# Row sums and ScalarE squares for the last layer norm, no biased copies, new orders

**Trace summary.** One profiled execution on the slowest core, in us unless ns is written; L12 is line 12 of the kernel. 1 busy time (PEld: TensorE's weight loads), 2 busy tenths in 40 slices (PEclk: granted clock), 3 DMA queues, 4 the chain that ended last, 5 costly groups with the idle time before them and its releaser, 6 DMA issues.

```text
span 234.8 us, 3272 instructions; the slowest of 8 cores (232.3 to 234.8 us)
## 1 busy us (share of the span) xinstructions
PE 222.0 (95%) x1106; PEld 165.5 (70%) x1106; DVE 166.5 (71%) x413; ACT 119.7 (51%) x264; POOL 66.7 (28%) x52
## 2 busy tenths in 40 slices
PE   7799999999899999999999999999999999999960
PEld 6487899889799999998796675475654854544320
DVE  0242986222867758668858797797998687999992
ACT  2555752221626230746862856657666557827342
POOL 0473400001700000120397006745660606050000
PEclk9999999999999999999999999999999999999995
DMA  5996390000000000000034000000000000001127
GB/s 95 368 304 213 43 328 6 3 0 0 6 0 0 0 3 3 0 1 0 3 61 163 0 0 4 0 0 1 0 0 3 1 0 0 0 0 49 45 53 216
DMA packets 6609, 11.56 MB, mean 49 GB/s; under 512 B 1216, under 2 KB 1856, under 8 KB 6592
## 3 DMA queue, kind: packets, MB, share of 16 engines
q1 hardware_dynamic: 6592, 11.35, 16.1%
HBM read 9.25 MB, written 2.10 MB: 48 GB/s over the span
## 4 chain that ended last, share of the span: by engine, by line
PE 69%; DVE 12%; issue 7%; POOL 5%; DMA 3%; ACT 3%; POOLq 1%; SPq 0%; DVEq 0%; ACTq 0%
PE bank_p L451 27%; PE bank_u L675 7%; PE bank_p L649 6%; PE bank_g L451 5%; DMA att<-in_w_l 3%; PE bank_g L675 3%; PE bank_g L459 3%; PE bank_g L458 3%; PE bank_u L451 2%; DVE att L1120 2%; DVE stats L1145 2%; PE bank_g L592 1%; PE bank_y L636 1%; POOL den_sum L1196 1%; POOL den_sum L1194 1%
## 5 line engine op out<-in xcount | busy, mean ns | idle before, releaser
L675 PE MATMUL bank_g<-att,y_out_late 128*128 128x512 f32 x64 | 28.8, 593 | 0.0
L675 PE MATMUL bank_u<-att,y_out 128*128 128x512 f32 x64 | 28.8, 593 | 0.0
L1221 POOL TENSOR_TENSOR x_l<-x,x_h 128x512 fp32r<-128x512 f32 x8 | 10.9, 1379 | 44.2 <-ACT x_h L894 44.2
L1120 DVE TENSOR_SCALAR att<-k_exp,ab 128x512 f32<-128x512 f32 x32 | 22.8, 769 | 0.5 <-issue 0.2
L1194 POOL TENSOR_TENSOR den_sum<-att 128x512 f32<-128x512 f32 x8 | 11.1, 1392 | 37.9 <-DVE att L1120 37.9
L675 PEld LDWEIGHTS bank_g<-att,y_out_late 128*128 128x128 f32 x64 | 11.9, 190 | 12.4 <-issue 11.5
L675 PEld LDWEIGHTS bank_u<-att,y_out 128*128 128x128 f32 x64 | 11.8, 190 | 11.7 <-issue 11.5
L451 PE MATMUL bank_p<-xt_h,wg_h 128*128 128x256 f32 x64 | 18.3, 285 | 0.0
L451 PE MATMUL bank_p<-xt_h,wg_l 128*128 128x256 f32 x64 | 18.2, 284 | 0.0
L451 PE MATMUL bank_p<-xt_l,wg_h 128*128 128x256 f32 x64 | 18.2, 284 | 0.0
L993 DVE SCALAR_TENSOR_TENSOR z_l<-z_h,bank_p 128x512 fp32r<-128x512 f32 x14 | 9.5, 684 | 12.2 <-ACT z_h L782 12.1
(11 more groups left out here) (213 smaller groups left out, 605.4 us busy)
## 6 DMA issues: line engine op xcount, KB each, us to landing
xt_in<-in_xt SPq DMA_DIRECT2D x4, 256.0 KB, 7.1
att<-in_w_l SPq DMA_DIRECT2D x4, 256.0 KB, 8.1
x<-in_w_o SPq DMA_DIRECT2D x4, 256.0 KB, 6.2
x<-in_w_v SPq DMA_DIRECT2D x4, 256.0 KB, 8.5
wg_stage<-in_w_g SPq DMA_DIRECT2D x4, 256.0 KB, 9.4
x<-in_xn SPq DMA_DIRECT2D x2, 512.0 KB, 6.1
x_late<-in_xn SPq DMA_DIRECT2D x2, 512.0 KB, 6.0
out<-x SPq DMA_DIRECT2D x4, 256.0 KB, 3.0
```

The costliest lines, as they stand in the source:

```text
L675: mm = pe.matmul(b.t[:], y_out[pair][:, h, i, y_cols(layer, ot)], att[n][:, i, :], start=i == 0, stop=i == KD - 1)
L1120: nc.vector.tensor_scalar(att[n][:, i, :], k_exp[n][:], ab[:, pair, h, 0, i:i + 1], ab[:, pair, h, 1, i:i + 1], mult, vmax).then_inc(att_v ...
L1221: nc.gpsimd.tensor_tensor(x_l[pair][:, t, :], x_of(pair, layer)[:, t, :], f32(x_h[pair][:, t, :]), ALU.subtract).then_inc(x_lo.sem, 1)
```

**Starting point.**

| what | value |
| --- | --- |
| time, median of 3 runs | 238.45 us (238.32 to 238.66) |
| profiled execution: own time / span of the slowest core | 236.55 us / 234.8 us |
| spans of the 8 cores | 232.3 to 234.8 us |
| PE busy | 222.0 us (95%) |
| DVE busy | 166.5 us (71%) |
| ACT busy | 119.7 us (51%) |
| POOL busy | 66.7 us (28%) |
| granted TensorE clock, mean of a core | 0.987 to 0.991 |

**Reference program.**

```python
x = layernorm(x + L0(x, adj))     # two gated graph kernels from 512x512 projections, per graph
x = layernorm(x + L1(x, adj))     # relu(adj @ (x @ att.T) + bm[:, None]); att = softmax(leaky_relu(q + k))
x = layernorm(x + L2(x, adj))     # the same form, own wq, wk, bm
x = layernorm(x + L3(x, adj))     # x + adj.T @ x + bias3
# x: (32, 256, 512) fp32, layernorm over the last axis (512), eps 1e-5
# bm has one value for each of the 256 rows: a constant along the axis of the layernorm
```

**Patch.**

- L3's statistics: the addition of `bias3` also gives the row sum; VectorE makes minus the mean of it. ScalarE squares the centred row with an accumulated sum for each of the two tiles, and takes Ln and Exp of that. `bn_stats` and `bn_aggr` are gone in L3, and stay in the other layer norms.
- The biased copies (XB) are gone: VectorE adds the plain residual, without `bm`, which is constant along the axis of the layer norm that follows.
- `ORDERS` is new for PE, ACT, DVE and POOL.

```diff
+SUMMED_BY_ACT = {'L3'}
...
 # ORDERS["PE"], its last lines
-    ... U.1.1.0.0 QT.1.1.1 DEN.1.1.0 U.1.1.0.1 L3.0.0 U.1.1.1.0 DEN.1.1.1 U.1.1.1.1 L3.1.0 L3.0.1 L3.1.1
+    ... U.1.1.0.0 QT.1.1.1 L3.0.0 DEN.1.1.0 U.1.1.0.1 U.1.1.1.0 DEN.1.1.1 U.1.1.1.1 L3.0.1 L3.1.0 L3.1.1
 # ORDERS["ACT"], its last stages
-    ... DEN.1.1.1 L3.0.0 STA.1.1.0 NRM.1.1.0 L3N.0.0 STA.1.1.1 NRM.1.1.1 L3.1.0 L3N.1.0 L3.0.1 L3N.0.1 L3.1.1 L3N.1.1
+    ... L3.0.0 DH.1.1.1 NRM.0.1.1 L3N.0.0 DEN.1.1.1 STA.1.1.0 NRM.1.1.0 STA.1.1.1 NRM.1.1.1 L3.0.1 L3N.0.1 L3.1.0 L3N.1.0 L3.1.1 L3N.1.1
 # ORDERS["DVE"], its last stages
-    ... L3.0.0 DL.1.1.1 STA.1.1.0 L3N.0.0 NRM.1.1.0 RES.1.1.1 STA.1.1.1 L3.1.0 NRM.1.1.1 L3.0.1 L3N.1.0 L3N.0.1 L3.1.1 L3N.1.1
+    ... L3.0.0 AV.1.1.1.1 RES.1.1.0 NRM.0.1.1 DL.1.1.1 STA.1.1.0 NRM.1.1.0 RES.1.1.1 STA.1.1.1 L3.0.1 NRM.1.1.1 L3.1.0 L3N.0.0 L3N.0.1 L3.1.1 L3N.1.0 L3N.1.1
...
 # ScalarE
             def rstd_of(s, pair, key, h):
 
+                if key[0] in SUMMED_BY_ACT:
+                    act.wait_ge(neg_mean_known[s].sem, neg_mean_known[s].after(pair, key))
+                    x = x1[pair] if key[0] == "KV" else x2[pair] if key[0] == "L3" else x_after(pair, key[1])
+                    for j in range(NT):
+                        ins = nc.scalar.activation(squares[:, j, :], x[:, NT * h + j, :], ACT.Square,
+                                                   bias=neg_mean[:, pair, s, h, j:j + 1], accum_out=sq_sum[:, pair, s, h, j:j + 1])
+                    act_own.link(act, ins)
+                    act_own.link(act, nc.scalar.activation(log_var[:, pair, s, h, :], sq_sum[:, pair, s, h, :], ACT.Ln,
+                                                           bias=eps_col[:, 0:1], scale=1.0 / D))
+                    nc.scalar.activation(rstd[:, pair, s, h, :], log_var[:, pair, s, h, :], ACT.Exp, scale=-0.5).then_inc(rstd_known[s].sem, 1)
+                    return
...
-            def bias_residual(pair, layer, h):
-
-                s, stage = ((0, ("KVN", h)), (1, ("NRM", 0, h)))[layer]
-                for j in range(NT):
-                    done = (normed, normed_1)[j][s]
-                    act.wait_ge(done.sem, done.after(pair, stage))
-                    t = NT * h + j
-                    nc.scalar.activation(x_after(pair, layer)[:, t, :], x_of(pair, layer)[:, t, :], ACT.Identity,
-                                         bias=bm[:, layer, j:j + 1]).then_inc(x_biased.sem, 1)
...
 # VectorE
+            def minus_mean(pair, s, h):
+                nc.vector.tensor_scalar(neg_mean[:, pair, s, h, :], row_sum[:, pair, s, h, :], -1.0 / D, None,
+                                        mult).then_inc(neg_mean_known[s].sem, 1)
...
             def sta(pair, layer, h):
-                    dve.wait_ge(x_biased.sem, x_biased.after(pair, ("XB", layer, h), j + 1))
+                    if j:
+                        s, stage = ((0, ("KVN", h)), (1, ("NRM", 0, h)))[layer]
+                        dve.wait_ge(normed_1[s].sem, normed_1[s].after(pair, stage))
                     dve.wait_ge(b.free, b.read(pair, ("U", layer, h, 1)))
-                    nc.vector.scalar_tensor_tensor(t, u[att_set(pair, h)][:, j, :], neg_bm[:, layer, j:j + 1], t, vmax, add).then_inc(added.sem, 1)
+                    nc.vector.scalar_tensor_tensor(t, u[att_set(pair, h)][:, j, :], neg_bm[:, layer, j:j + 1],
+                                                   x_of(pair, layer)[:, NT * h + j, :], vmax, add).then_inc(added.sem, 1)
...
             def l3(pair, h):
-                    nc.vector.tensor_tensor(t, b.t[:], bias_bc[:], add).then_inc(b.free, 1)
+                    nc.vector.scalar_tensor_tensor(t, b.t[:], 1.0, bias_bc[:], mult, add,
+                                                   accum_out=row_sum[:, pair, 1, h, mt:mt + 1]).then_inc(b.free, 1)
                     dve.wait_ge(b.free, b.read(pair, ("L3", h)))
-                    ins = nc.vector.bn_stats(stats[:, pair, 1, h, mt, :], t)
-                dve_own.link(dve, ins)
-                dve_carrier()
-                for j in range(NT):
-                    ins = nc.vector.bn_aggr(mean_var[:, pair, 1, h, j, :], stats[:, pair, 1, h, j, :])
-                ins.then_inc(var_known[1].sem, 1)
-                dve.wait_ge(var_known[1].sem, var_known[1].after(pair, ("L3", h)))
-                nc.vector.tensor_scalar(neg_mean[:, pair, 1, h, :], mean_var[:, pair, 1, h, 1, 0:1], -1.0, None,
-                                        mult).then_inc(neg_mean_known[1].sem, 1)
+                minus_mean(pair, 1, h)
```

More of the change, by code:

```diff
@@ L24 @@
     "PE": """
[L25 to L33, removed]
+    ZL.0.0 ZL.0.1 WO.0.0 ZL.0.2 WO.0.1 ZL.0.3 GL.0.0 ZG.0.0 LT.0.0 ZG.0.1 V.0.0 V.0.1 V.0.2 V.0.3 ZG.0.2 ZG.0.3
@@ new lines @@
+    GL.0.1 GG.0.0 RB.0.0 LT.0.1 RB.0.1 HB.0.0 GG.0.1 ZL.1.0 WO.0.2 ZL.1.1 ZL.1.2 HB.0.1 ZL.1.3 KT.0.0 GL.1.0 GL.1.1
+    LT.1.0 KT.0.1 ZG.1.0 WO.0.3 LT.1.1 ZG.1.1 RB.1.0 KV.0.0 ZG.1.2 ZG.1.3 GG.1.0 GG.1.1 KV.0.1 HB.1.1 YA.0.0.0
+    YB.0.0.0 RB.1.1 HB.1.0 V.1.0 QK.0.0.0 V.1.1 V.1.2 QT.0.0.0 V.1.3 KT.1.0 YA.0.0.1 YB.0.0.1 KT.1.1 KV.1.0
+    U.0.0.0.0 QK.0.0.1 KV.1.1 DEN.0.0.0 U.0.0.0.1 YA.1.0.0 QT.0.0.1 YA.1.0.1 YB.1.0.0 YB.1.0.1 QK.1.0.0 U.0.0.1.0
+    QK.1.0.1 QT.1.0.0 U.0.0.1.1 DEN.0.0.1 U.1.0.0.0 QT.1.0.1 YA.0.1.0 YB.0.1.0 DEN.1.0.0 U.1.0.0.1 YA.0.1.1 YB.0.1.1
@@ L34 @@
+    QK.0.1.0 U.1.0.1.0 QK.0.1.1 QT.0.1.0 U.1.0.1.1 DEN.1.0.1 QT.0.1.1 U.0.1.0.0 DEN.0.1.0 YA.1.1.0 U.0.1.0.1
+    YA.1.1.1 YB.1.1.0 YB.1.1.1 QK.1.1.0 U.0.1.1.0 QT.1.1.0 QK.1.1.1 U.0.1.1.1 DEN.0.1.1 U.1.1.0.0 QT.1.1.1 L3.0.0
+    DEN.1.1.0 U.1.1.0.1 U.1.1.1.0 DEN.1.1.1 U.1.1.1.1 L3.0.1 L3.1.0 L3.1.1
     """,
     "ACT": """
-    XT.0.0 WL.0.0 XT.0.1 WL.0.1 WL.0.2 XT.0.2 WL.0.3 XT.0.3 WS.0.0 ZL.0.0 WS.0.1 WS.0.2 WS.0.3 WG.0.0 WG.0.1 ZL.0.1
-    ZL.0.2 ZL.0.3 WG.0.2 WG.0.3 WO.0.0 WO.0.1 SM.0.0 WO.0.2 GE.0.0 WO.0.3 ZG.0.0 ZG.0.1 V.0.0 V.0.1 V.0.2 V.0.3
@@ L38 @@
[L38 to L47, removed]
+    XT.0.0 WL.0.0 WL.0.1 XT.0.1 XT.0.2 WL.0.2 XT.0.3 WL.0.3 WS.0.0 WS.0.1 WS.0.2 ZL.0.0 ZL.0.1 ZL.0.2 WS.0.3 WG.0.0
@@ new lines @@
+    ZL.0.3 WG.0.1 WG.0.2 WG.0.3 WO.0.0 WO.0.1 SM.0.0 WO.0.2 WO.0.3 GE.0.0 ZG.0.0 ZG.0.1 V.0.0 V.0.1 V.0.2 V.0.3
+    XT.1.0 XT.1.1 ZG.0.2 GE.0.1 ZG.0.3 GL.0.0 XT.1.2 GL.0.1 GG.0.0 XT.1.3 HE.0.0 ZL.1.0 ZL.1.1 GG.0.1 ZL.1.2 HE.0.1
+    ZL.1.3 KT.0.0 GE.1.0 KT.0.1 GL.1.0 GE.1.1 ZG.1.0 ZG.1.1 ZG.1.2 KV.0.0 ZG.1.3 KVN.0.0 XS.0.0.0 GL.1.1 GG.1.1
+    GG.1.0 YA.0.0.0 YB.0.0.0 HE.1.1 KV.0.1 HE.1.0 V.1.0 QK.0.0.0 KVN.0.1 XS.0.0.1 V.1.1 TB.0.0.0 V.1.2 V.1.3
+    YA.0.0.1 KT.1.0 YB.0.0.1 KT.1.1 KV.1.0 DH.0.0.0 DEN.0.0.0 QK.0.0.1 KVN.1.0 KV.1.1 KVN.1.1 YA.1.0.0 TB.0.0.1
@@ new lines @@
+    YA.1.0.1 STA.0.0.0 YB.1.0.0 YB.1.0.1 NRM.0.0.0 XS.0.1.0 QK.1.0.0 DH.0.0.1 TB.1.0.0 DEN.0.0.1 QK.1.0.1 DH.1.0.0
+    TB.1.0.1 YA.0.1.0 STA.0.0.1 NRM.0.0.1 XS.0.1.1 DEN.1.0.0 YB.0.1.0 YA.0.1.1 YB.0.1.1 DH.1.0.1 QK.0.1.0 TB.0.1.0
+    QK.0.1.1 STA.1.0.0 DEN.1.0.1 DH.0.1.0 NRM.1.0.0 DEN.0.1.0 TB.0.1.1 YA.1.1.0 STA.1.0.1 NRM.1.0.1 YA.1.1.1
+    YB.1.1.0 YB.1.1.1 QK.1.1.0 DH.0.1.1 TB.1.1.0 STA.0.1.0 NRM.0.1.0 QK.1.1.1 DEN.0.1.1 DH.1.1.0 STA.0.1.1 TB.1.1.1
+    DEN.1.1.0 L3.0.0 DH.1.1.1 NRM.0.1.1 L3N.0.0 DEN.1.1.1 STA.1.1.0 NRM.1.1.0 STA.1.1.1 NRM.1.1.1 L3.0.1 L3N.0.1
@@ L48 @@
+    L3.1.0 L3N.1.0 L3.1.1 L3N.1.1
     """,
     "DVE": """
[L50 to L58, removed]
@@ L59 @@
-    QM.1.1.1 QK.1.1.1 AV.1.1.0.0 AV.1.1.0.1 RES.0.1.1 DL.1.1.0 STA.0.1.1 AV.1.1.1.0 RES.1.1.0 NRM.0.1.1 AV.1.1.1.1
-    L3.0.0 DL.1.1.1 STA.1.1.0 L3N.0.0 NRM.1.1.0 RES.1.1.1 STA.1.1.1 L3.1.0 NRM.1.1.1 L3.0.1 L3N.1.0 L3N.0.1 L3.1.1
-    L3N.1.1
+    WL.0.0 WL.0.1 WL.0.2 WL.0.3 WS.0.0 WS.0.1 ZL.0.0 ZL.0.1 WS.0.2 ZL.0.2 WG.0.0 ZL.0.3 WG.0.1 WS.0.3 WO.0.0 WG.0.2
+    WO.0.1 WG.0.3 WO.0.2 SM.0.0 WO.0.3 SM.0.1 ZG.0.0 ZG.0.1 V.0.0 V.0.1 GL.0.0 LT.0.0 V.0.2 V.0.3 ZG.0.2 GL.0.1
+    GG.0.0 ZG.0.3 LT.0.1 RB.0.0 HB.0.0 RB.0.1 GG.0.1 ZL.1.0 EG.0.0 ZL.1.1 ZL.1.2 HB.0.1 ZL.1.3 EG.0.1 KT.0.0 GL.1.0
@@ new lines @@
+    GL.1.1 KT.0.1 ZG.1.0 LT.1.0 LT.1.1 RB.1.0 ZG.1.1 KV.0.0 KVN.0.0 ZG.1.2 ZG.1.3 GG.1.1 GG.1.0 KV.0.1 HB.1.1 RB.1.1
+    HB.1.0 KVN.0.1 QM.0.0.0 QK.0.0.0 EG.1.0 EG.1.1 AV.0.0.0.0 KT.1.0 AV.0.0.0.1 QM.0.0.1 KT.1.1 KV.1.0 KVN.1.0
+    QK.0.0.1 DL.0.0.0 KV.1.1 RES.0.0.0 KVN.1.1 STA.0.0.0 AV.0.0.1.0 AV.0.0.1.1 QM.1.0.0 QK.1.0.0 NRM.0.0.0 QM.1.0.1
+    DL.0.0.1 AV.1.0.0.0 AV.1.0.0.1 QK.1.0.1 RES.0.0.1 STA.0.0.1 DL.1.0.0 NRM.0.0.1 AV.1.0.1.0 AV.1.0.1.1 QM.0.1.0
+    RES.1.0.0 STA.1.0.0 QK.0.1.0 QM.0.1.1 QK.0.1.1 DL.1.0.1 AV.0.1.0.0 AV.0.1.0.1 NRM.1.0.0 RES.1.0.1 DL.0.1.0
@@ L62 @@
+    STA.1.0.1 NRM.1.0.1 RES.0.1.0 STA.0.1.0 AV.0.1.1.0 QM.1.1.0 AV.0.1.1.1 QK.1.1.0 QM.1.1.1 QK.1.1.1 DL.0.1.1
+    AV.1.1.0.0 AV.1.1.0.1 NRM.0.1.0 RES.0.1.1 STA.0.1.1 DL.1.1.0 AV.1.1.1.0 L3.0.0 AV.1.1.1.1 RES.1.1.0 NRM.0.1.1
+    DL.1.1.1 STA.1.1.0 NRM.1.1.0 RES.1.1.1 STA.1.1.1 L3.0.1 NRM.1.1.1 L3.1.0 L3N.0.0 L3N.0.1 L3.1.1 L3N.1.0 L3N.1.1
     """,
     "POOL": """
-    XT.0.0 XT.0.1 XT.0.2 XT.0.3 WS.0.0 WS.0.1 WS.0.2 WS.0.3 XT.1.0 XT.1.1 XT.1.2 XT.1.3 XS.0.0.0 V.1.0 XS.0.0.1
```

(24 more changed lines are left out.)

**Predicted.** TensorE was taken to bound the kernel nearly to the end, with the last graph's chain setting the end. 0.3 + 0.6 us, less a little for the worst core, gave about 0.75 us, so 237.7 us, between 236.8 and 238.6.

**Effect.** The edit saved 0.61% of the run time.

The kernel after takes 237.4 us against 238.56 us before (medians). The ratio is 0.9939, with a 95% interval of 0.9924 to 0.9954, so 1.46 us less (238.56 x 0.0061; 1.1 to 1.8 by the interval). Executions in which one die ran at a lower clock are left out of all comparisons here, and stand only in the median of 237.4 us (two of six; the other four have a median of 237.29 us).

What follows compares the result with a forecast made beforehand.

Steps and rivals of the forecast that it cites:

- a shorter end alone: Last graph's chain: Ln sooner (0.6 us) and a TensorE wait filled (0.3 us), a little less for the worst core, about 0.75 us.
- TensorE bounds the kernel, and the copies free an engine that isn't the bound: TensorE is busy nearly to the end; removing 11.4 us of ScalarE copies frees an engine busy 18.7 of 30 us.
- I give the middle nothing: Stretch before the end: no gain from the removed copies, with 0.5 us either way left for the new orders.
- The rival, new waits from refitted orders: Where TensorE has no slack, two or three new waits of about 0.5 us outweigh the shorter end: 239.2 us; slower 0.16.
- VectorE should keep up, and the last addition starts when the bank is full: Last graph's chain: without bn_stats and bn_aggr VectorE's last addition starts at about 226.7 us, where before it was 228.23.
- Ln 0.35 to 0.85 us sooner: Last graph's layer norm: after two squares on ScalarE, Ln starts at 229.1 to 229.6 us instead of 229.95; summed as 0.6.
- the estimated 1.5 to 2.0: Last graph's two squares on ScalarE, with accumulator, forecast at 0.75 to 1.0 us each.
- 0.3 us from the order of the last L3 stages: Near the end: L3 of graph (0, 1), input ready early, goes where TensorE waited 0.28 us for VectorE's reading of a bank.
- A change of function table for the squares: Last chain: ScalarE having to change its table for the squares would also make the kernel slower; slower had 0.16.

**Why the direction came out, the size only in part, and which step failed.**

The prediction was 237.7 us, faster, from a shorter end alone. The measured median is 237.4 us, and by the ratio 0.9939 (0.9924 to 0.9954) the gain is 1.46 us where 0.75 was forecast. It has two causes, by the traces and runs of about equal size (0.71 us and 0.7 us net). That the time falls well inside the forecast range of 236.8 to 238.6 us is in part luck: about half of the gain came from a place that the prediction put at nothing.

**The end, 0.71 us (mean of the cores, and much the same on each).** TensorE needs 0.40 us less from the first product of the graph layers to its last product (100.54 us against 100.94), and the last Ln follows that product after 2.98 us instead of 3.29. Neither the statistics nor the orders do this by themselves. With the new statistics and the old orders the kernel took 1.0059 (1.0021 to 1.0096) of the time before. With the new orders and bn_stats it took 1.0112 (1.0090 to 1.0135). The orders put the first graph's L3 ahead of VectorE work that frees a bank for TensorE, which pays only once that L3 is short: with bn_stats TensorE waits 1.5 us there, and on six of 8 cores 1.5 us more ahead of its last product. The squares hold up the last graph's layer norm on ScalarE unless they are moved. The new statistics don't gain by being a shorter chain. From the start of VectorE's last addition to the last Ln, bn_stats and bn_aggr take 1.72 us, row sums and squares 2.49 us (2.84 in after, where ScalarE was still busy). They gain by taking work off VectorE, which in before began that addition 1.57 us after TensorE's last product (228.23 - 226.66) and in after 0.14.

**The middle, 0.7 us on the slowest core.** In the old orders a GpSimd subtraction starts at the very boundary between two VectorE instructions, at about 111 us. Which goes first differs from core to core. Where GpSimd does, VectorE stands (a pair takes 1.98 us instead of 0.88, later ones 2.83 instead of 0.88) and the core loses 2.1 us. In traces of kernels with the old orders there, 9 of 40 cores lost it, and they are just the 9 on which GpSimd went first; with the new orders, none of 40. With eight cores and the slowest counted, an execution escapes it in 0.13 of the cases ((31/40)^8), if the cores are independent. The new orders of 100 to 125 us put into the old kernel, without the biased copies (whose removal alone gave 1.0011), gave 0.9970 (0.9954 to 0.9986).

One run doesn't confirm this split. With the new statistics and the new orders after 125 us alone the kernel took 0.9934 (0.9896 to 0.9973) of the time before, as little as with the whole change, although 4 of its 8 profiled cores lost the 2.1 us. Its interval still holds the 0.9970 that the end's 0.71 us would give.

The Trainium skill (GPSIMD Engine Reference, section Specifications) says that GpSimd shares its SBUF interfaces with VectorE, and that they contend where the VectorE instruction has two SBUF inputs or runs in a 2-port mode. The 1.98 us pair of the trace has two SBUF inputs, in agreement. The pair of 1.71 us (0.62 alone) has one, which would need the 2-port mode; no trace here shows the mode.

Point by point:

- "TensorE bounds the kernel, and the copies free an engine that isn't the bound": right. The old kernel without the copies took 1.0011 (0.9987 to 1.0036).
- "I give the middle nothing": this step failed. The new orders there keep cores from losing 2.1 us, worth 0.7 us in the time of the slowest core. The trace at hand had no core that lost the 2.1 us, and its 236.55 us, beside timed 238.3 us and more, was the sign that it lacked something. The rival, new waits from refitted orders, had the right place and the wrong sign for the whole change. Its mechanism was real in parts: 0.40 us are lost on every core ahead of the first U product, and with bn_stats the new orders gave TensorE its two waits of 1.5 us.
- "VectorE should keep up, and the last addition starts when the bank is full": right, 0.14 us after the last product.
- "Ln 0.35 to 0.85 us sooner", 0.6 in the sum: mis-sized. It is 0.31 us, counted from the last product. The squares took 1.5 us as a pair (228.35 to 229.86; each starts 0.71 us after the one before, and each has an instruction of 0.19 us behind it that reads the accumulator), the low end of the estimated 1.5 to 2.0. The missing part is 0.4 us in which ScalarE still normalised the graph before.
- "0.3 us from the order of the last L3 stages": about right as a net, 0.40 us. The last three L3 products became 0.8 us shorter and 0.4 us was lost ahead of them.
- A change of function table for the squares: none. The trace of after has one table load, at 0.73 us. The Trainium skill (ScalarE activation tables: per-element evaluation and per-set limits, section What a function is on this engine) says that functions of one set need no switch, and by this trace the squares need none beside Ln and Exp.

What stays open: in the traces the start costs 0.25 us (from the first V product of L0 to the first product of the second pair's L0, 25.33 us against 25.08) and the middle 0.2 us in after, on cores that lose nothing to GpSimd (0.3 us with the new orders of 100 to 125 us alone), so that the parts are known to some tenths only. The cores also differ by what happens ahead of the first V product, which comes 37.5 to 39.9 us into the span in the trace of before. That scatter is as large as the 2.1 us, and nothing here explains it. The new order stores the first graph 10 us later (224.99 instead of 214.65 us). Stored early again, the kernel took 0.9944 (0.9914 to 0.9974), which is the same as after, although the time from the last normalisation to the end fell from 3.77 to 3.37 us in one trace each.

**What to carry to other kernels.**

Where the slowest of several cores counts, compare the profiled execution's time with the timed ones before summing from its rows: a trace 2 us faster than the median can lack what makes the median, and the spread of the cores' spans (1.07 us here) is itself something to shorten. Look at what keeps an engine behind as well as at the length of the last chain: here the longer chain won, because it left VectorE less to do. A change of instructions and a refit of the order can each be slower alone (1.006 and 1.011) and faster together (0.994), so judge them as a pair as well. Taking work off an engine that isn't waited for, 11.4 us here, bought nothing that could be measured (1.0011, 0.9987 to 1.0036).

**What the runs showed of the hardware.**

- A meeting of VectorE and GpSimd on the same instant goes either way, core by core, from the same program: 0.88 and 1.59 us (31 of 40 cores), or 1.98 and 1.28 us (9 of 40). Nothing in between was seen, and even a VectorE instruction on 128x2 elements took 0.94 us behind a GpSimd subtraction instead of 0.23.
- A ScalarE activation of 128x512 with an accumulated sum took 0.71 us plus an instruction of 0.19 us that reads the accumulator, partly overlapped. On VectorE that reading took 0.08 us.
- The end came 3.1 to 4.9 us after the last normalisation, for the same bytes, differing by core within one execution (4.2 to 6.1 us with the new orders and bn_stats).
